# Token weights that travel with the rows, a packed low-rank B, and rings of four buffers in a routed feed-forward kernel

## The chip, the core and the metric

The kernel runs on one core of a Trainium2 chip. The metric is the device time of one execution in microseconds (us). The kernel before takes 1625.37 us, the median of three runs (1623.47 to 1626.22).

## What is computed

A long-convolution layer is followed by a mixture of experts (E = 8 experts, two per token, hidden width F = 128, with a low-rank path of rank 16 beside each). Only the second part is touched here:

```
scores = softmax(x @ G);  w = the two largest scores of a token, zero elsewhere
gated  = silu(x @ gate_w[e].T) * (x @ up_w[e].T)
out    = sum over e of  w[e] * (gated @ down_w[e].T + (x @ lora_A[e].T) @ lora_B[e].T)
x      = x + tanh(g_ffn) * out          # x here is layernormed on the way into the experts
```

There are 4096 tokens of 1024 values.

## The kernel before, in words

The program has three blocks, one after the other, with a barrier of all engines between them.

`attend` (to about 1011 us of the span) does the convolution, adds the residual, stores the result rows to `out`, stores the normalised rows to `normed` in DRAM, and splits all weights into a high and a low part that it stores in DRAM as `whi` and `wlo`. A tile of these holds 832 values per partition: 800 of the large matrices and, at the end, 32 (BQ) of the low-rank B.

`route_tokens` (about 1011 to 1064 us) chooses two experts for each token, sorts the 8192 choices by expert into 71 slots of 128 rows, and makes tables: `token` (which row of `normed` a slot's row is), `dest` (the row of `out` to which the result is added) and `weight_at` (where the token's weight lies in the DRAM array `token_weights`). SyncE (SP) loads the weights of experts 0 and 1 here and stores the token weights; GpSimd (POOL) issues the gathers of the first two slots.

`experts_on_slots` (from about 1064 us to the end) goes through the 71 slots in order. For each slot the tensor engine transposes the gathered rows (L1166), multiplies them by the expert's gate, up and A matrices (L1179 to L1181), turns the hidden values (L1206, L1207) and multiplies by down and B (L1195 to L1198, with `lora_b` in L1198). ScalarE (L1109) and VectorE (L1133) scale the two halves of the result by the token weight `wrow` and put them into `made`. `xt_ready` counts transposed slots, `d_ready` finished second products, `d_out` copied halves, `scattered` finished scatters (16 each).

POOL's program of this block is written out for all 71 slots. Its order sets the order of all indirect DMAs: for each slot a gather of rows three slots ahead (L796), the scatter of the slot before (L1062), and a gather of 128 token weights (L1052). A scatter is an indirect DMA that adds 128 rows of 4 KB to `out` in DRAM. Each one waits until the scatter before it has landed:

```
eng.wait_ge(d_out[0], k + 1)
eng.wait_ge(d_out[1], k + 1)
if k:
    eng.wait_ge(scattered, 16 * k)
```

`slot_rows`, `made` and `wrow` have two buffers each. A copy of slot k into `made` waits for the scatter of slot k - 2. Expert weights have two buffers too: SP loads expert x when expert x - 2 is done, first the three pieces of B (L777), then four pairs of `wt_hi` and `wt_lo` (L783), each pair issued when the one before has landed.

## Time and profile before

| | us |
|---|---|
| median of three runs | 1625.37 (1623.47 to 1626.22) |
| the profiled execution | 1619.27 |
| its span, from first to last instruction | 1617.5 |
| first instruction of the experts' block | about 1063.9 |
| first scatter issued | 1084.83 |
| last scatter issued | 1605.04 |

The page divides the span into 40 slices of 40 us; the experts' block is the last 14 of them. TensorE is 89% busy over the whole span, but that is mostly the first block. The chain of work that ended last is followed back from the last instruction, so in the experts' block it tells what sets the pace. In the chain, a piece named "DMA out<-made,dest" is a scatter from its issue on POOL to its landing; "issue" is time in which the engine waited for nothing the profile shows.

### The profile page before, as it was taken

The page shows a single profiled execution, that of the slowest core. Times are in us where ns is not written, and L with a number is a line of the kernel's source. Part 1 is how long each engine was busy: PE and PEld are TensorE (multiplying, and loading weights), DVE is VectorE, ACT ScalarE, POOL GpSimd, SP SyncE. Part 2 cuts the span into 40 slices and gives each one's busy share as a digit, 9 for nine tenths or more (in the row PEclk, how much of TensorE's full clock was granted, in tenths as well). Part 3 has the DMA queues.
Part 4 walks back from the last instruction along what each step waited for, and adds up shares of the span by engine and source line. Part 5 has one row for each costly group of instructions (what it writes and reads, how often), then busy time and mean ns, then how long its engine had stood idle before and what let it go on. Part 6 is the DMA issues. An engine that isn't in the chain of part 4 may idle for free. (4 is left out here: it accounts for less than half of the span.)

```text
span 1617.5 us, 32903 instructions
## 1 busy us (share of the span) xinstructions
PE 1438.4 (89%) x10482; PEld 1389.6 (86%) x10483; DVE 1141.3 (71%) x1770; ACT 774.1 (48%) x1359; POOL 1135.7 (70%) x765
## 2 busy tenths in 40 slices
PE   4999999999999999999999997369888897788883
PEld 4999999999999999999999996368778787788772
DVE  3999999999999999999999995834333343343331
ACT  5656566566566566566566561023233232233331
POOL 7988988988988988988988980325444454444442
PEclk9999999999999999999999997579999999999997
DMA  5776776776776676776676661636878977879674
GB/s 193 224 219 206 223 218 202 225 219 206 220 218 204 223 221 206 218 222 204 219 224 204 217 211 61 188 91 142 222 182 186 228 156 194 205 165 228 142 154 66
DMA packets 119819, 313.61 MB, mean 194 GB/s; under 512 B 31136, under 2 KB 31648, under 8 KB 119776
## 3 DMA queue, kind: packets, MB, share of 16 engines
q1 hardware_dynamic: 97072, 238.78, 47.5%
q0 software_dynamic: 22720, 74.50, 21.8%
q8 instruction: 14, 0.23, 0.1%
q14 instruction: 13, 0.11, 0.0%
HBM read 214.07 MB, written 99.68 MB: 194 GB/s over the span
## 5 line engine op out<-in xcount | busy, mean ns | idle before, releaser
L529 DVE TENSOR_REDUCE oT<-z 128x128 f32<-128x1280 f32 x256 | 380.5, 1486 | 7.8
L630 PE MATMUL Y<-kvhi,t_hi 128*128 128x288 f32 x1280 | 382.6, 299 | 0.0
L631 PE MATMUL Y<-kvlo,t_hi 128*128 128x288 f32 x1280 | 377.7, 295 | 0.0
L632 PE MATMUL Y<-kvhi,t_lo 128*128 128x288 f32 x1280 | 377.0, 295 | 0.0
L304 POOL TENSOR_TENSOR kvlo<-kv,kvhi 128x1152 fp32r<-128x1152 f32 x128 | 340.8, 2688 | 0.0
L1062 POOL DMA_INDIRECT out<-made,dest x71 | 113.9, 1604 | 241.6 <-DMA out<-made,dest 223.3
L287 POOL TENSOR_TENSOR kv<-cT 128x768 f32<-128x768 f32 x128 | 238.6, 1864 | 7.8 <-DMA cT<-in_c 7.8
L631 PEld LDWEIGHTS Y<-kvlo,t_hi 128*128 128x128 f32 x1280 | 240.9, 188 | 0.0
L632 PEld LDWEIGHTS Y<-kvhi,t_lo 128*128 128x128 f32 x1280 | 240.8, 188 | 0.0
L630 PEld LDWEIGHTS Y<-kvhi,t_hi 128*128 128x128 f32 x1280 | 240.6, 188 | 0.0
L512 DVE TENSOR_TENSOR z<-Y,qT 128x512 f32<-128x512 f32 x256 | 176.8, 691 | 50.4 <-PE Y L632 41.5
L1179 PE MATMUL GU<-wt_hi,xu_hi 128*128 x568 | 174.8, 308 | 0.0
L1181 PE MATMUL GU<-wt_lo,xu_hi 128*128 x568 | 168.1, 296 | 0.0
L1180 PE MATMUL GU<-wt_hi,xu_lo 128*128 x568 | 167.7, 295 | 0.0
L1125 DVE TENSOR_TENSOR xu_lo<-XU,xu_hi 128x1024 fp32r<-128x1024 f32 x71 | 86.9, 1225 | 108.2 <-ACT xu_hi L1088 99.6
L1166 PE MATMUL XU<-const_ident,slot_rows 128*128 128x128 f32 x568 | 83.1, 292 | 82.9 <-DMA slot_rows<-normed,token 71.8
L630 PE MATMUL Y<-kvhi,u_hi 128*128 128x288 f32 x512 | 155.0, 303 | 0.0
L632 PE MATMUL Y<-kvhi,u_lo 128*128 128x288 f32 x512 | 151.2, 295 | 0.0
L631 PE MATMUL Y<-kvlo,u_hi 128*128 128x288 f32 x512 | 150.9, 295 | 0.0
L1166 PEld LDWEIGHTS XU<-const_ident,slot_rows 128*128 128x128 f32 x568 | 67.0, 148 | 95.8 <-DMA slot_rows<-normed,token 50.0
L298 POOL TENSOR_TENSOR diff<-kv 128x576 f32<-128x576 f32 x64 | 92.1, 1438 | 80.3 <-ACT kv L348 80.2
L359 ACT CAST kvhi<-kv 128x1152 fp32r<-128x1152 f32 x128 | 140.9, 1151 | 0.3 <-POOL kv L290 0.3
(161 smaller groups left out, 3463.6 us busy)
## 6 DMA issues: line engine op xcount, KB each, us to landing
cT<-in_c SPq DMA_DIRECT2D x32, 768.0 KB, 8.1
t_hi<-khi SPq DMA_DIRECT2D x64, 384.0 KB, 3.7
t_lo<-klo SPq DMA_DIRECT2D x64, 384.0 KB, 5.0
u_hi<-kshi SPq DMA_DIRECT2D x64, 320.0 KB, 5.9
u_lo<-kslo SPq DMA_DIRECT2D x64, 320.0 KB, 6.9
x_nat<-in_x SPq DMA_DIRECT2D x32, 512.0 KB, 4.1
out<-x_new SPq DMA_DIRECT2D x32, 512.0 KB, 4.8
normed<-n SPq DMA_DIRECT2D x32, 512.0 KB, 7.5
```

The source lines that it names most:

```text
L287: nc.gpsimd.tensor_tensor(view(o, [[YC, NC // 2], [IB, ND - 1], [1, IB]], IB), view(cc, [[WR, NC // 2], [0, ND - 1], [1, IB]]), view(cc, [ ...
L304: nc.gpsimd.tensor_tensor(kvlo[h][:, c0:c0 + NC // 2, :], kv[:, c0:c0 + NC // 2, :], kvhi[h][:, c0:c0 + NC // 2, :].bitcast(F32), ALU.subt ...
L359: nc.scalar.copy(kvhi[h][:, c0:c0 + NC // 2, :], kv[:, c0:c0 + NC // 2, :]).then_inc(kvhi_done, 1)
L512: nc.vector.tensor_tensor(view(zz, [[ZC, 2], [2 * SK, ND], [2, IB]]), view(y, [[HALF, 2], [IB, ND], [1, IB]]), view(q, [[WR, 2], [0, ND], ...
L529: nc.vector.tensor_reduce(oT[p][:, 2 * r:2 * r + 2, h * IB:(h + 1) * IB], view(z[s][:], [[ZC, 2], [2, IB], [2 * IB, ZS], [1, 2]]), AX.XY, ...
L630: nc.tensor.matmul(out, w_hi[:, w], m_hi[:, c, :], start=start, stop=False)
L631: nc.tensor.matmul(out, w_hi[:, w], m_lo[:, c, :], start=False, stop=False)
L632: return nc.tensor.matmul(out, w_lo[:, w], m_hi[:, c, :], start=False, stop=stop)
L1166: mm = nc.tensor.transpose(XT[:, c * P:(c + 1) * P], xr[p][:, c * P:(c + 1) * P], ident[:])
L1179: nc.tensor.matmul(out, xt_hi[p][:, c, :], wh, start=c == 0, stop=False)
L1180: nc.tensor.matmul(out, xt_lo[p][:, c, :], wh, start=False, stop=False)
L1181: mm = nc.tensor.matmul(out, xt_hi[p][:, c, :], wl, start=False, stop=c == NC - 1)
```

## The change

- A row of `normed` is 1032 values (RW) in place of 1024. The last 8 hold the token's weights for the 8 experts, written by the DMA that wrote `token_weights`. The gather of a slot brings them along. A new VectorE instruction per slot (`row_weight`) multiplies these 8 by a 0/1 mask `own` of the slot's expert and sums them into `wrow`. POOL's 71 gathers of token weights, and `weight_at` and `found`, are gone.
- Low-rank B: SP copies the pieces of B out of `whi` and `wlo` into packed DRAM arrays `bhi` and `blo`, 16 copies of 512 pieces of 128 bytes, during routing. A load of B is then 16 rows of 4 KB in place of 512 pieces of 128 bytes.
- `slot_rows`, `made` and `wrow` have four buffers. POOL issues four gathers in the routing block, after the token weights have been stored, and then gathers four slots ahead. A copy into `made` waits for the scatter of slot k - 4. The scatters are as before, whole and one after the other.
- The engines' loops over slots run over four slots in place of two.

```diff
+RW = L + E
+NB = 4
+BACK = SLOTS // NB
...
+    def pack(self, eng, w_d, b_d, e):
+        part = bass.AP(tensor=w_d.tensor, offset=w_d.offset + NT // E * e * P * WT + WQ,
+                       ap=[[WT, P], [P * WT, NT // E], [1, BQ]])
+        to = bass.AP(tensor=b_d.tensor, offset=b_d.offset + e * R * L, ap=[[NT // E * BQ, P], [BQ, NT // E], [1, BQ]])
+        eng.dma_start(to, part).then_inc(self.packed, 16)
+
+    def load_b(self, eng, bhi_d, blo_d, e):
+        for n, d in enumerate((bhi_d, bhi_d, blo_d)):
+            eng.dma_start(self.lb[n * ST:n * ST + R, e % 2, :].bitcast(F32), d[e]).then_inc(self.landed, 16)
...
-        for n, d in enumerate((whi_d, whi_d, wlo_d)):
-            to = self.lb[n * ST:n * ST + R, e % 2, :].bitcast(F32).rearrange("r (m q n) -> r m q n", m=P // R, n=BQ)
-            part = bass.AP(tensor=d.tensor, offset=d.offset + NT // E * e * P * WT + WQ,
-                           ap=[[P // R * WT, R], [WT, P // R], [P * WT, NT // E], [1, BQ]])
-            eng.dma_start(to, part).then_inc(self.landed, 16)
...
+                V.tensor_tensor(keep.own[:], expert[:].rearrange("p (s o) -> p s o", o=1).to_broadcast([P, SG, E]),
+                                iota[:, 0:E].rearrange("p (o e) -> p o e", o=1).to_broadcast([P, SG, E]), ALU.is_equal)
                 eng.wait_ge(idx_done, 1)
...
             @block.sync
             def _(eng):
                 eng.wait_ge(weights.lb_zero, 1)
+                eng.dma_start(spare_d, normed_d[0:P, 0:L]).then_inc(spare_out, 16)
                 for e in range(2):
                     weights.load(eng, whi_d, wlo_d, e)
-                eng.dma_start(spare_d, normed_d[0:P, :]).then_inc(spare_out, 16)
                 eng.wait_ge(rt, at["weights"])
                 eng.dma_start(weight_d, wt[:]).then_inc(weight_out, 16)
+                for e in range(2):
+                    weights.pack(eng, whi_d, bhi_d, e)
+                    weights.pack(eng, wlo_d, blo_d, e)
+                eng.wait_ge(weights.packed, 64)
+                for e in range(2):
+                    weights.load_b(eng, bhi_d, blo_d, e)
+                for e in range(2, E):
+                    weights.pack(eng, whi_d, bhi_d, e)
+                    weights.pack(eng, wlo_d, blo_d, e)
                 eng.wait_ge(weights.landed, 2 * LANDED)
...
+                eng.wait_ge(weight_out, 16)
                 eng.wait_ge(token_done, 1)
-                for k in range(2):
+                for k in range(NB):
                     rows.gather(eng, keep, normed_d, k)
...
-                row_weights(0)
-                row_weights(1)
                 for k in range(SLOTS):
-                    if k == 0:
-                        eng.wait_ge(xt_ready, 1)
-                        rows.gather(eng, keep, normed_d, 2)
-                    if k + 3 < SLOTS:
-                        eng.wait_ge(xt_ready, k + 2)
-                        rows.gather(eng, keep, normed_d, k + 3)
+                    if k + NB < SLOTS:
+                        eng.wait_ge(xt_ready, k + 1)
+                        eng.wait_ge(wrow_done, k + 1)
+                        rows.gather(eng, keep, normed_d, k + NB)
                     if k:
                         scatter(k - 1)
-                        if k + 1 < SLOTS:
-                            row_weights(k + 1)
...
+                def row_weight(k, q):
+                    eng.wait_ge(xr_in[q], 4 * (k - q) + 16)
+                    if not (isinstance(k, int) and k < NB):
+                        eng.wait_ge(d_out[0], k - NB + 1)
+                        eng.wait_ge(d_out[1], k - NB + 1)
+                        eng.wait_ge(wrow_done, k - NB + 1)
+                    at = slice(k, k + 1) if isinstance(k, int) else bass.ds(k, 1)
+                    nc.vector.scalar_tensor_tensor(out=own_weight[q][:], in0=xr[q][:, L:RW], scalar=1.0,
+                                                   in1=keep.own[:, at, :].rearrange("p o e -> p (o e)"), op0=ALU.mult,
+                                                   op1=ALU.mult, accum_out=wrow[q][:]).then_inc(wrow_done, 1)
...
-                    eng.wait_ge(w_in[p], 8 * (k - p) + 16)
-                    if not (isinstance(k, int) and k < 2):
-                        eng.wait_ge(scattered, 16 * (k - 1))
-                    nc.vector.tensor_scalar(made[p][:, HALF:L], D[1][:], wrow[p][:, 0:1], None, ALU.mult).then_inc(d_out[1], 1)
+                    eng.wait_ge(wrow_done, k + 1)
+                    if not (isinstance(k, int) and k < NB):
+                        eng.wait_ge(scattered, 16 * (k - NB + 1))
+                    nc.vector.tensor_scalar(made[q][:, HALF:L], D[1][:], wrow[q][:, 0:1], None, ALU.mult).then_inc(d_out[1], 1)
```

POOL's instructions from the routing block into the first slots, before (L796 is the gather of rows, L1052 the gather of token weights, L1062 the scatter; the words in brackets are the semaphores that the instruction waits for):

```order
L796 DMA slot_rows<-normed,token 128x1024 [waits token_done]
L796 DMA slot_rows<-normed,token 128x1024
L842 UNCONDITIONAL_BRANCH
L1045 UNCONDITIONAL_BRANCH [waits barrier_Pool_Activation_PE_DVE_SP_gather]
L1052 DMA wrow<-token_weights,weight_at 128x1 x2
L796 DMA slot_rows<-normed,token 128x1024 [waits xt_ready3] x3
L1062 DMA out<-made,dest 4224x1024 [waits d_out1,d_out0]
L1052 DMA wrow<-token_weights,weight_at 128x1 [waits d_out1,d_out0]
L796 DMA slot_rows<-normed,token 128x1024 [waits xt_ready3]
L1062 DMA out<-made,dest 4224x1024 [waits scattered,d_out1,d_out0]
```

The same place in the changed kernel, where L807 is the gather of rows and L1077 the scatter:

```order
L807 DMA slot_rows<-normed,token 128x1032 [waits token_done,weight_out]
L807 DMA slot_rows<-normed,token 128x1032 x3
L853 UNCONDITIONAL_BRANCH
L1069 UNCONDITIONAL_BRANCH [waits barrier_Pool_Activation_PE_DVE_SP_gather]
L807 DMA slot_rows<-normed,token 128x1032 [waits wrow_done,xt_ready3] x2
L1077 DMA out<-made,dest 4224x1024 [waits d_out1,d_out0]
L807 DMA slot_rows<-normed,token 128x1032 [waits wrow_done,xt_ready3]
L1077 DMA out<-made,dest 4224x1024 [waits scattered,d_out1,d_out0]
```

Four gathers stand before the barrier in place of two, and between two scatters there is one gather in place of two.

SP at the end of the routing block and at the first later expert, before (L777 loads B, L783 the large matrices, L942 is a copy of 128 rows that fills spare output rows):

```order
L783 DMA wt_lo<-wlo 128x800
L942 DMA out<-normed 16x8192
L944 DMA token_weights<-wt 128x32x8 [waits rt]
L842 UNCONDITIONAL_BRANCH [waits weight_out,spare_out,weights_landed]
L1038 UNCONDITIONAL_BRANCH [waits barrier_Pool_Activation_PE_DVE_SP_release]
L1042 TENSOR_LOAD ends
L1042 ISA x2
L777 DMA lora_b<-whi 16x32x32 [waits d_ready]
```

And in the changed kernel from the store of the token weights on (L780 packs B, L785 loads it; the row pair of L780 comes six times in all after the loads, of which two stand here):

```order
L955 DMA normed<-wt 128x32x8 [waits rt]
L780 DMA bhi<-whi 512x1x32
L780 DMA blo<-wlo 512x1x32
L780 DMA bhi<-whi 512x1x32
L780 DMA blo<-wlo 512x1x32
L785 DMA lora_b<-bhi 16x1024 [waits packed]
L785 DMA lora_b<-bhi 16x1024
L785 DMA lora_b<-blo 16x1024
L785 DMA lora_b<-bhi 16x1024 x2
L785 DMA lora_b<-blo 16x1024
L780 DMA bhi<-whi 512x1x32
L780 DMA blo<-wlo 512x1x32
```

The copy to the spare rows has moved ahead of the weights, and the packing, a wait for its first four copies, the loads of B and twelve more copies stand between the store of the token weights and the barrier.

## Rows read from the trace of the kernel before

**Rows 1.** The page: the span, and the chain that ended last.
```profile
span 1617.5 us, 32903 instructions
...
DMA 28%; issue 4%; PE 1%; POOLq 0%; ACT 0%; DVE 0%; POOL 0%
```

**Rows 2.** The chain that ended last, 1080 to 1618 us: start, duration, what.
```profile
1084.83 6.16 DMA out<-made,dest
...
1127.28 7.46 DMA out<-made,dest
...
1329.20 10.06 DMA out<-made,dest
...
1354.63 1.87 issue
...
1453.36 6.43 DMA out<-made,dest
...
1496.79 1.56 issue
...
1512.77 6.27 DMA out<-made,dest
1519.85 6.25 DMA out<-made,dest
...
1576.82 6.35 DMA out<-made,dest
1583.99 6.67 DMA out<-made,dest
1591.48 6.08 DMA out<-made,dest
...
1598.38 5.84 DMA out<-made,dest
...
1605.04 1.57 POOL out L1062
```

**Rows 3.** Who waited for whom, 1080 to 1617 us: total, times, longest.
```profile
POOL out L1062 <- DMA out<-made,dest: 223.3, 67, 6.8
...
ACT made L1109 <- DMA wrow<-token_weights,weight_at: 55.6, 22, 6.2
```

**Rows 4.** TensorE in order of time, in the first slots: start, duration, operation.
```profile
1083.03 0.27 PE L1206 MATMUL HT<-const_ident,h 128*128 128x128 f32 x1
...
1088.97 0.27 PE L1206 MATMUL HT<-const_ident,h 128*128 128x128 f32 x1
```

**Rows 5.** POOL in order of time: start, duration, operation, idle before it.
```profile
1056.98 1.13 POOL L796 DMA_INDIRECT slot_rows<-normed,token  x1 [4.24 <-DVE token L931]
1058.42 0.96 POOL L796 DMA_INDIRECT slot_rows<-normed,token  x1 [0.30 <-issue]
1064.58 0.95 POOL L1052 DMA_INDIRECT wrow<-token_weights,weight_at  x1 [5.20 <-POOLq L842]
```

**Rows 6.** DMA between 1056 and 1066 us, busy tenths in 40 slices of 0.25 us.
```profile
DMA  0000000000099569999895789841000000000000
```

**Rows 7.** All engines in order of time, around and in the routing block.
```profile
1010.98 0.17 DVE L561 TENSOR_TENSOR logits<-XP,p_small 128x8 f32<-128x8 f32 x1 [3.94 <-ACT p_small L446]
1011.92 1.76 DVE L868 MEMSET lora_b<- 128x2048 f32 x1 [0.78 <-PEq L194]
...
1031.56 0.57 SPq L944 DMA_DIRECT2D token_weights<-wt  x1
...
1056.46 0.23 DVE L931 TENSOR_SCALAR token<-IDX 128x72 uint32<-128x72 f32 x1 [1.41 <-PE IDX L997]
```

**Rows 8.** DMA issues of the whole span: the last number is us to landing.
```profile
token_weights<-wt SPq DMA_DIRECT2D x1, 128.0 KB, 12.0
```

**Rows 9.** SP's issues of line 777: ns, minimum/median/maximum; first and last start.
```profile
L777 SPq DMA_DIRECT2D lora_b<-wlo x8: 609/637/2326, 1015.2 to 1454.0; - x8
```

**Rows 10.** SP in order of time, the first load of a later expert.
```profile
1127.09 1.33 SPq L777 DMA_DIRECT2D lora_b<-whi  x2
...
1135.35 0.36 SPq L783 DMA_DIRECT2D wt_hi<-whi  x1
```

More of the change, by code:

```diff
@@ L1088, in high, with slot @@
                     nc.scalar.copy(xt_hi[p][:], XT[:].rearrange("p (c n) -> p c n", c=NC)).then_inc(xhi_done, 1)
-                def slot(k, p, first=False, last=False):
+                def slot(k, q, first=False, last=False):
+                    p = q % 2
                     if not last:
@@ L1237, in _ @@
                 slot(0, 0, first=True)
-                slot(1, 1)
-                with eng.Fori(1, SLOTS // 2) as j:
-                    for p in range(2):
-                        slot(2 * j + p, p)
-                slot(SLOTS - 1, 0, last=True)
+                for q in range(1, NB):
+                    slot(q, q)
+                with eng.Fori(1, BACK) as j:
+                    for q in range(NB):
+                        slot(NB * j + q, q)
+                for k in range(NB * BACK, SLOTS):
+                    slot(k, k % NB, last=k == SLOTS - 1)
                 finish(SLOTS - 1, 0)
```

110 lines of the change are left out of this document (56 added, 54 removed).

## The prediction, made before the changed kernel was run

> **What bounds the kernel now.** I read the page first: of the whole span, 28% stands in the last chain as one kind of piece, the scatter to `out` [rows 1]. The chain by time shows where. From 1084.83 us on, nothing but scatters follow each other, 70 of them with their landings and the issue of the 71st at 1605.04 [rows 2]. A quiet scatter lands 6.25 to 6.27 us after its issue, and the next is issued 0.81 us after that (1512.77 + 6.27 to 1519.85), a period of 7.08 us [rows 2]. The 69 periods from the first issue to the 70th, 513.6 us, would be 488.5 at that pace, so 25 us are excess. The waits agree: POOL waited 223.3 us in 67 scatters for the one before, while ScalarE's 55.6 us of waiting for token weights lie beside this chain [rows 3]. TensorE could go faster: with rows present, one slot follows the other by 5.94 us (1083.03 to 1088.97) [rows 4]. So the experts' block is a serial chain of scatters, 1.1 us per slot slower than its compute. The change leaves these scatters whole and serial; only what disturbs them, and what precedes the first, can move.
>
> **Start of the chain: 4.1 us later.** Four gathers are issued before the barrier instead of two. The second started 1.44 us after the first and took 0.96 [rows 5]; two more, with the 0.30 between issues, cost POOL 2.5 us. But the next block begins only at 1063.9 (POOL's first instruction in it is at 1064.58, [rows 5]), 4.5 us after POOL's last gather was issued, while the barrier after the first block cost 0.78 [rows 7]. The DMA row fits better: the two gathers' data run from about slice 11 to slice 28, 1058.75 to 1063.1, and 0.8 us later the block starts [rows 6]. I take it that the block waits for the gathers to land. Four of them at 2.1 us each then end at 1067.15, and the start moves by 4.1 us. The bounds are 2.5 (issue alone counts) and 5 (each delayed like the first, with its ramp). The fill of the pipeline after it, 1064 to 1084.83, has the same work.
>
> SP is not last there, unless the packing is slow. The store of the token weights was issued at 1031.56 and took 12.0 to land [rows 7, 8], 1043.6; it now stands behind less. Then come four pack copies (3 us with landing), six loads of B and twelve more copies at an issue of 0.64 us, the median of the old 512-piece loads of B [rows 9]: 18 x 0.64 = 11.5, so SP is through at about 1058, nine us before the gathers. The gathers' new wait for the token weights is met 13 us early (1043.6 against 1056.98). The mask `own` lies in VectorE's 1.41 us of waiting before `token` [rows 7]; it is one operation on 576 values, which I estimate at under 1 us. If it didn't fit, it would cost what sticks out, at most 1 us.
>
> **Bubbles in the chain: 2.6 us less.** Three times POOL found the scatter before landed and the copy into `made` not done: issue pieces of 1.87 and 1.56 where 0.55 is normal [rows 2], and one of 0.85. That is 1.3 + 1.0 + 0.3. With four buffers the compute may be up to four slots ahead, and it gains 1.1 us per slot on the scatters, so it is. What is late next is always the scatter before. The gathers do not block POOL: rows of slot k + 4 are asked for when slot k is transposed and its weight made, both far in the past by then. The 71 new VectorE operations on 8 values lie in an engine that waits; nothing for them.
>
> **Loads of B: 2.9 us less.** The first load of a later expert keeps 512-piece transfers on the engines from 1127.09 to 1135.35, when the first large pair is issued [rows 10]. The scatter issued in it took 7.46 instead of 6.25. There are six such loads; the scatters issued nearest to them exceed 6.25 by 1.2, 1.1, 0.5, 0.2, 0.25 and 0.2 (first and last: 7.46 and 6.43, [rows 2]), together 3.4. The new loads are 48 rows of 4 KB against a scatter's 128; I leave them 0.5 in all. The bound is 0 if the disturbance stems from a load falling there at all. The remaining 19 us of excess come from the pairs of `wt_hi` and `wt_lo`, as large as before: the worst is the 10.06 us at 1329.20 [rows 2]. They will meet scatters at other phases, which I price at 0 with 4 us to either side.
>
> **Removed gathers of token weights, moved row gathers: 3.3 us less.** This term is the unknown one. Among the last scatters, those at 1576.82, 1583.99 and 1591.48 had a token gather behind them on the queue and no row gather: 6.35, 6.67 and 6.08; the one at 1598.38 had neither: 5.84 [rows 2]. The first three average 6.37, no better than the 6.25 with both, so a row gather costs a scatter nothing that shows. The last may be shorter because nothing is queued behind it, or because the compute had ended. The ends: -0.5 us for each of 66 scatters (5.84 against 6.35), or 33 us; and +0.3 (6.67 against 6.35), or 21 us, if the row gather, issued 1.3 us earlier in the place of the token gather, runs into the scatter's tail. I take -0.05, near the three rows with token gathers, as the new row gather stands exactly where they stood.
>
> The Trainium skill (DMA: Bandwidth & Descriptors, Two DMAs through the same engine are not ordered) says that descriptors of one queue start in order but are pipelined, so that an early gather may begin before the scatter's writes are finished. In rows 2 nothing separates this from noise; by it the term would be the +21 us end or a part of it.
>
> **Tail: 0.8 us less.** Compute ends two slots earlier against the scatters, so about two more of them run at 5.84 instead of 6.25.
>
> **Sum.** 4.1 - 2.6 - 2.9 - 3.3 - 0.8 = -5.5, on the profiled execution's 1619.3 (span 1617.5 and 1.8 around it): 1613.8. The median of the runs lies 6.1 above the profiled one, which gives 1619.9; I predict 1620. What a measurement can tell from no change is 0.2%, 3.3 us.
>
> **Rivals.**
>
> A, the token gathers held up every scatter. For it: 5.84 at the end. Against: 6.08 at 1591.48 with a token gather, so a quarter of a us at most is theirs. At -0.25 the term is 16.5 instead of 3.3, and the time is 1607.
>
> B, the row gather now rides on the scatter. It is issued right after the scatter instead of 1.3 us later, and its data run while late engines still write. From +0.13 us per scatter on the kernel is slower than before (5.5 + 3.3 = 8.8 over 66); at +0.25, 16.5 us, the time is 1620 + 3.3 + 16.5 = 1640. For it: both use the same 16 engines, and scatters with weight pairs beside them are the long ones. Against: the average with and without row gather behind is the same.
>
> C, packing holds the barrier. SP's slack is 9 us over 12 copies after the first loads, so it decides from 1.4 us per copy. At 2.33, the longest issue of a 512-piece load [rows 9], the twelve take 28 us, SP ends near 1079, the start moves by 16 instead of 4.1, and the time is 1632. The first such loads did show this length, with a full queue behind them; here the queue has been emptied by the wait for the first four.
>
> The Trainium skill (DMA: Bandwidth & Descriptors, Specifications) calls pieces under 512 bytes below line rate because of a read-modify-write, which speaks against 128-byte copies within DRAM. No row here shows such a copy; by that rule C's price holds.
>
> D, the change does not do what it says: disturbances only move. The bubbles stem from long scatters, and a large pair issued at once meets the scatter that B met before. Then 2.6, 2.9 and 3.3 vanish, and with the start 4.1 and the tail 0.8 the time is 1629.
>
> **How the numbers follow.** Forecast 0.50 (1612 to 1627, a few us for the phases of the pairs), A 0.17, B 0.13, C 0.07, D 0.13. Faster by over 0.2%: A, and 0.36 of the forecast's half, 0.53. Within 0.2%: 0.13 of the forecast, 0.03 of C and 0.08 of D, 0.24. Slower: B's 0.13, 0.04 of C, 0.05 of D and 0.01 of the forecast, 0.23. The range from 1604 to 1632 holds the forecast, most of A, D, half of C and the small end of B.
>
> **What the profile after would show.** The first scatter issued near 1089 instead of 1084.83, and DMA of four gathers before the block begins. Issue pieces between scatters all 0.55. Quiet scatters of 6.2; at 6.0 A is right, at 6.5 B. SP's twelve copies issued by 1060, or C. Still some scatters of 7 to 10 us beside the weight pairs, with an excess over the quiet pace near 19 us. The prediction is wrong if the quiet period changes by more than 0.1 us, or if the start moves by more than 6 us.

## The result, and the profile after

The changed kernel takes 1615.93 us (median of ten runs, 1610.10 to 1619.17) against 1623.03 (1619.71 to 1626.22) for ten runs of the kernel before on the same chip. The ratio is 0.9953, with an interval of 0.9939 to 0.9967: By this ratio it is 7.6 us less (7.1 by the two medians), where 5.5 were forecast. The profiled execution took 1613.66 us. The kernel before is faster here than in its first three runs (1623.03 instead of 1625.37), so the forecast median of 1620 is 4 us too high, although the gain is larger than forecast.

The page of the changed kernel, the lines that answer to [rows 1]:

```profile
span 1611.9 us, 33012 instructions
...
DMA 27%; issue 3%; PE 2%; POOL 0%; ACT 0%; POOLq 0%; DVE 0%; DVEq 0%; ACTq 0%
```

The chain that ended last, as in [rows 2] (start, duration, what), around the first scatter and around the first pair of large matrices:

```profile
1089.90 0.76 DVE made L1156
1090.71 0.79 issue
1091.49 6.23 DMA out<-made,dest
...
1127.18 6.19 DMA out<-made,dest
1133.44 0.55 issue
1134.01 0.19 issue
1134.20 6.12 DMA out<-made,dest
```

The experts' block is still a chain of 71 scatters, each waiting for the one before. The two profiled executions differ by 5.6 us of span. The first scatter's issue and the last one's cut this into three parts:

| us | before | after | difference |
|---|---|---|---|
| start of the span to the first scatter's issue | 1084.83 | 1091.49 | +6.66 |
| first scatter's issue to the 71st one's | 520.21 | 509.92 | -10.29 |
| 71st issue to the end of the span | 12.46 | 10.49 | -1.97 |

In the middle part, 70 periods of 7.08 us would be 495.6. So the excess over the quiet pace fell from 24.6 to 14.3 us. Of these 10.3 us, 2.7 are three gaps of the kernel before, in which a scatter was issued 1.12 to 2.15 us after the landing of the one before it, where 0.82 is usual; the changed kernel has none. Periods with no load beside them average 7.186 us before and 7.142 after, but one of the three gaps lies in such a period; without it the mean before is 7.15, the same as after. So some 7 us lie in the periods beside loads.

POOL's last scatter of the changed kernel:

```profile
1601.41 1.55 POOL L1077 DMA_INDIRECT out<-made,dest  x1 [5.35 <-DMA out<-made,dest]
```

The busy share of the DMA engines at the end, in 40 slices of 0.4 us. Before, from 1602 to 1618 us:

```profile
DMA  9999000000004984999980000000000000000000
```

After, from 1596 to 1612 us:

```profile
DMA  0907799993000000009888799970000000000000
```

The last data end at about 1610.4 before and 1606.8 after. The program runs on for 7.1 us behind them before, and for 5.1 after.

### The start

POOL of the changed kernel in order of time, the four gathers ahead of the barrier (compare [rows 5]):

```profile
1057.94 1.13 POOL L807 DMA_INDIRECT slot_rows<-normed,token  x1 [4.90 <-DVE token L944]
1059.37 0.96 POOL L807 DMA_INDIRECT slot_rows<-normed,token  x1 [0.30 <-issue]
```

The DMA row between 1056 and 1072 us, in slices of 0.4 us (compare [rows 6]):

```profile
DMA  0000000009679996799999899930000000000000
```

TensorE's first work of the block (start, duration, operation, idle before), first of the kernel before, then of the changed one:

```profile
1065.03 1.94 PE L1166 MATMUL XU<-const_ident,slot_rows 128*128 128x128 f32 x8 [8.60 <-issue]
```

```profile
1068.83 1.94 PE L1193 MATMUL XU<-const_ident,slot_rows 128*128 128x128 f32 x8 [12.12 <-issue]
```

The gathers' data run until about 1066.8, and TensorE begins 2.0 us behind them; in the kernel before the data ended at 1063.1, and it began 1.9 us behind. That is 3.80 us later, of which 0.96 is a later issue of the first gather. But from the first transposes to the first scatter the changed kernel takes 22.7 us and the old one 19.8, for the same 98 matmul records. The granted clock differs. In each row: the window from the first transposes to the first scatter, its length, then busy time and count of PE, PE's weight loads, VectorE, ScalarE and POOL, and then the clock (1.00 is 2.4 GHz, 0.50 is 1.2 GHz), the DMA share and GB/s. Before, and after:

```profile
1065.03:1084.83 19.80, 15.14 (x98) 14.18 (x99) 6.16 (x10) 7.01 (x12) 4.30 (x6) 0.82 0.28 81
```

```profile
1068.83:1091.49 22.66, 18.00 (x98) 17.01 (x99) 6.33 (x14) 6.99 (x12) 1.89 (x2) 0.70 0.17 48
```

In the kernel before the clock rose to 1.00 at about 1072.2 and stayed there through the fill. In the changed one it rose at 1078.8, fell back to 0.50 at 1082.2, after a stretch in which TensorE had been busy for 1.20 us, and rose again at 1085.6. The same work took 2.9 us more.

It is tempting to blame the longer idle time of TensorE before (12.12 us instead of 8.60). The profiles of the experiments below speak against it. The changed kernel with B unpacked had 12.37 us of idle time and filled in 19.87 us; the one with two early gathers had 9.60 and took 22.24:

```profile
1070.59:1090.46 19.87, 15.21 (x98) 14.22 (x99) 6.33 (x14) 7.00 (x12) 1.89 (x2) 0.82 0.17 49
```

```profile
1066.42:1088.66 22.24, 17.58 (x98) 16.58 (x99) 6.32 (x14) 7.01 (x12) 3.37 (x5) 0.72 0.32 96
```

Fourteen profiles fall into two groups. In seven (before, packed before, no B, B unpacked, no loads, no row gathers, halves) the fill takes 19.3 to 20.1 us at a mean clock of 0.81 or 0.82, after idle times of 8.6 to 13.0 us. In the other seven it takes 21.9 to 23.0 us at 0.70 to 0.72, after 9.4 to 13.0 us. All three profiles of the old start are in the first group; kernels with the changed start are in both. What decides is not shown. Whether the change makes the longer fill more likely stays open too: both profiles of the changed kernel itself have it, kernels with the same start do not.

### SP

SP's packing during routing, one line for the first copy, and one for the last; then SP's loads for the first later expert (L785 loads B, L794 the large matrices; compare [rows 10]):

```profile
1025.50 11.00 SPq L780 DMA_DIRECT2D bhi<-whi  x1
...
1051.19 0.64 SPq L780 DMA_DIRECT2D blo<-wlo  x1
...
1131.78 0.78 SPq L785 DMA_DIRECT2D lora_b<-bhi  x2
...
1136.79 0.36 SPq L794 DMA_DIRECT2D wt_hi<-whi  x1
```

The first copy's issue took 11 us, behind sixteen weight loads and the store of the token weights (that this is the reason is not shown). The other fifteen took about 0.64 each, and the last was issued 6.75 us before the first gather. Their landings, from the group of line 780 (least, median, most):

```profile
DMA to landing us min/median/max: 2.4/2.9/13.2
```

The Trainium skill (DMA: Bandwidth & Descriptors, Specifications) puts pieces under 512 bytes below line rate. Whatever the 128-byte copies paid for that, SP had the time for it here.

In the block itself the load of B is now issued in 0.78 + 0.42 us, and the first large pair follows 3.1 to 5.0 us after it, in all six cases; it was 7.2 to 8.3 in five of six before.

VectorE's new mask, and the wait that is left behind it (compare [rows 7]):

```profile
1055.25 0.75 DVE L941 TENSOR_TENSOR own<-expert,const_iota 128x576 f32<-128x576 f32 x1
1056.76 0.23 DVE L944 TENSOR_SCALAR token<-IDX 128x72 uint32<-128x72 f32 x1 [0.76 <-PE IDX L1018]
```

### The profile page after: what moved, and what is told of

Same layout as the page of the kernel before. It is cut to its first block and busy times, and to the rows that moved or that the text cites. A ratio compares the mean times of both kernels' runs of the same rounds, so it can differ in the third digit from the quotient of the medians.

```text
span 1611.9 us, 33012 instructions
## 1 busy us (share of the span) xinstructions
PE 1436.5 (89%) x10482; PEld 1387.0 (86%) x10483; DVE 1147.7 (71%) x1911; ACT 774.4 (48%) x1359; POOL 1066.8 (66%) x694
## 5 line engine op out<-in xcount | busy, mean ns | idle before, releaser
L1077 POOL DMA_INDIRECT out<-made,dest x71 | 112.6, 1586 | 317.5 <-DMA out<-made,dest 251.4
L518 DVE TENSOR_TENSOR z<-Y,qT 128x384 f32<-128x384 f32 x256 | 140.4, 548 | 0.0
```

What stands on the lines that cost most here:

```text
L518: nc.vector.tensor_tensor(view(zz, [[ZC, 2], [2 * IB, ND - 1], [2, IB]], 1), view(y, [[HALF, 2], [IB, ND - 1], [1, IB]], IB), view(q, [[WR ...
```

## The experiments

Ratios are to the kernel before, run on the same chip beside them. Its medians there are 1620.44 us (for two early, unpacked, packed before, halves), 1622.94 (with token gathers, no row gathers, no B, rings of two) and 1621.54 (changed again, no loads, pairs first, single loads). "First issue" and "chain" are the issue of the first scatter and the time from there to the issue of the 71st (in the two kernels with halves, to its second half), in the profiled execution.

| kernel | us | ratio (interval) | first issue | chain |
|---|---|---|---|---|
| before | 1623.03 | 1 | 1084.83 | 520.21 |
| changed | 1615.93 | 0.9953 (0.9939 to 0.9967) | 1091.49 | 509.92 |
| changed, again | 1611.17 | 0.9939 (0.9921 to 0.9957) | 1093.41 | 506.47 |
| two gathers early | 1609.13 | 0.9931 (0.9917 to 0.9945) | 1088.66 | 508.11 |
| changed, B unpacked | 1618.02 | 0.9989 (0.9977 to 1.0000) | 1090.46 | 508.32 |
| before, B packed | 1612.01 | 0.9956 (0.9939 to 0.9974) | 1085.55 | 508.62 |
| halves | 1569.47 | 0.9687 (0.9667 to 0.9708) | 1087.67 | 469.59 |
| changed, with token gathers | 1624.21 | 1.0004 (0.9992 to 1.0015) | 1092.39 | 520.68 |
| changed, no later row gathers | 1623.16 | 1.0001 (0.9984 to 1.0017) | 1092.21 | 516.95 |
| before, no later loads of B | 1620.94 | 0.9990 (0.9978 to 1.0002) | 1086.82 | 516.87 |
| rings of two | 1744.94 | 1.0749 (1.0725 to 1.0773) | 1090.44 | 640.63 |
| changed, no later loads | 1600.11 | 0.9872 (0.9854 to 0.9889) | 1089.70 | 497.85 |
| changed, pairs first | 1614.69 | 0.9961 (0.9949 to 0.9974) | 1092.74 | 511.92 |
| halves, single loads | 1571.26 | 0.9703 (0.9679 to 0.9727) | 1089.52 | 469.49 |

### Two gathers ahead of the barrier

```diff
-                for k in range(NB):
+                for k in range(EARLY):          # EARLY = 2
                     rows.gather(eng, keep, normed_d, k)
...
+                for k in range(EARLY, NB):      # first thing in the experts' block
+                    rows.gather(eng, keep, normed_d, k)
```

> The changed kernel with two row gathers ahead of the barrier; the other two are issued by GpSimd right behind it. The first scatter of the changed kernel is issued at 1091.5 us, 6.7 later than before. Theory: the block waits for the gathers to land (3.8 us) and the longer idle time of TensorE lets its clock fall again in the first slots (2.9 us), so both come back: first scatter near 1085.5, time 4 to 7 us below the changed kernel (ratio to before near 0.992). Rival: the later start comes from the packing or the wait for the token weights, and the first scatter stays near 1091.

Measured: 0.9931, first scatter at 1088.66. TensorE's first transposes are at 1066.42 after 9.60 us of idle time, 2.41 us earlier than in the changed kernel, and again 2.0 us behind the end of the gathers' data, at 1064.4. So two of the four gathers before the barrier cost 2.4 us of the start, and the block waits for their landing. The other half of the expectation fails: the first scatter was to come at 1085.5, with a clock that no longer falls after the shorter idle time. The fill took 22.24 us at a clock of 0.72, nearly as long as the changed kernel's. The run times agree in direction: 0.9931 against 0.9953 and 0.9939, whose intervals overlap.

### B in 512 pieces again, in the changed kernel

```diff
-            eng.dma_start(self.lb[n * ST:n * ST + R, e % 2, :].bitcast(F32), d[e]).then_inc(self.landed, 16)
+            to = self.lb[n * ST:n * ST + R, e % 2, :].bitcast(F32).rearrange("r (m q n) -> r m q n", m=P // R, n=BQ)
+            part = bass.AP(tensor=d.tensor, offset=d.offset + NT // E * e * P * WT + WQ,
+                           ap=[[P // R * WT, R], [WT, P // R], [P * WT, NT // E], [1, BQ]])
+            eng.dma_start(to, part).then_inc(self.landed, 16)
...
-                    weights.pack(eng, whi_d, bhi_d, e)
-                    weights.pack(eng, wlo_d, blo_d, e)
```

> The changed kernel with B loaded in 512 pieces of 128 bytes from the unpacked arrays, as before, and no packing. Theory (the loads of B disturb the scatters beside them): sum of the scatters' periods up by 3 us over the changed kernel's 509.9, to 513, ratio to before 0.997. Rival one (most of the 10 us won in the chain is B, through everything behind it): 520 and a ratio above 1.0. Rival two (the buffers won it, B nothing): 510 and 0.995.

Measured: 0.9989, so without packing nearly the whole gain is gone (0.9989 - 0.9953 = 0.36%, 5.8 us; 8 us against the 0.9939 of the second measurement). The profiled execution was this kernel's fastest (1611.0 us, against a median of 1618), so its chain of 508.32 is not typical. What it does show is the delay of the first large pair. SP at one later expert (L788 loads B, L797 the large matrices), and POOL's scatters beside it:

```profile
1376.12 1.28 SPq L788 DMA_DIRECT2D lora_b<-whi  x2
1377.44 0.64 SPq L788 DMA_DIRECT2D lora_b<-wlo  x1
1383.77 0.34 SPq L797 DMA_DIRECT2D wt_hi<-whi  x1
```

```profile
1376.61 1.59 POOL L1072 DMA_INDIRECT out<-made,dest  x1 [4.44 <-DMA out<-made,dest]
...
1384.25 1.59 POOL L1072 DMA_INDIRECT out<-made,dest  x1 [4.77 <-DMA out<-made,dest]
```

A load of B is released by the end of an expert's last second product, which mostly falls within half a microsecond of a scatter's issue. In three transfers of 512 pieces it needs 7.65 us here and ends about when the next scatter is issued. Packed, the pair follows after 3.1 us at this expert in the changed kernel.

### B packed in the kernel before

```diff
+    def load_b(self, eng, bhi_d, blo_d, e):
+        for n, d in enumerate((bhi_d, bhi_d, blo_d)):
+            eng.dma_start(self.lb[n * ST:n * ST + R, e % 2, :].bitcast(F32), d[e]).then_inc(self.landed, 16)
...
+                for e in range(2, E):
+                    weights.pack(eng, whi_d, bhi_d, e)
+                    weights.pack(eng, wlo_d, blo_d, e)
```

> The kernel before with nothing but the packed B (two buffers, token gathers kept). Theory: the six loads of B stop disturbing, chain 520.2 down by 3 to 517, start unchanged, ratio 0.998. Rival one (B is most of the win): chain near 511, ratio 0.994. Rival two (B nothing, the buffers everything): chain 520, ratio 1.0.

Measured: 0.9956. This part alone gives as much as the whole change, 7.1 us. The excess over the quiet pace is 13.0 us instead of 24.6, although the three gaps are still there. The token gathers, which this kernel keeps, show in the gaps and in the end, 12.3 us after the last issue; its quiet periods, 7.121 us, are no longer than the changed kernel's.

### No loads of B at all for the later experts

The kernel before, without them:

```diff
-        for n, d in enumerate((whi_d, whi_d, wlo_d)):
+        for n, d in enumerate(() if singly else (whi_d, whi_d, wlo_d)):
...
-            eng.wait_ge(self.landed, LANDED * e + 48)
```

> The kernel before without the loads of B for experts 2 to 7 (it leaves these loads out and uses the B of experts 0 and 1 again). It measures all that the loads of B cost, and with the packed version what 48 rows of 4 KB still cost. Theory (the loads of 512 pieces cost about 7 us in all): ratio 0.994 to 0.996, chain 509. Rival (what packing won is in part something else, such as the order in the routing block): ratio 0.998.

Measured: 0.9990, no difference that can be told (0.994 to 0.996 were expected). That is the decisive run against the prediction's third term: if the 512 pieces cost time by being there, this kernel would have to be at least as fast as the packed one. It is 0.34% slower. SP and POOL show why:

```profile
1130.17 0.35 SPq L783 DMA_DIRECT2D wt_hi<-whi  x1
```

```profile
1130.05 1.61 POOL L1062 DMA_INDIRECT out<-made,dest  x1 [2.96 <-DMA out<-made,dest]
...
1139.41 1.60 POOL L1062 DMA_INDIRECT out<-made,dest  x1 [5.21 <-DMA out<-made,dest]
```

Without B the first large pair leaves 0.12 us after a scatter's issue, and this scatter's period is 9.36 us instead of 7.08. It happens three times (phases 0.12, 0.04 and 0.27: periods 9.36, 9.31 and 8.79). In the other three the pair leaves 6.7 to 6.8 after the issue, and the next period is long (8.35, 9.54, 8.59).

I then took all pairs of ten profiles (before, changed twice, two early, unpacked, before packed, before without B, with token gathers, without row gathers, pairs first; 240 pairs), sorted by the time between the last scatter's issue and the pair's:

| pair issued after a scatter's issue, us | pairs | this period over 7.08 | next period over 7.08 |
|---|---|---|---|
| 0 to 1 | 12 | +2.27 | +0.06 |
| 1 to 2 | 8 | +0.96 | +0.76 |
| 2 to 3 | 77 | +0.18 | +0.47 |
| 3 to 4 | 69 | +0.40 | +0.50 |
| 4 to 5 | 32 | +0.88 | +0.36 |
| 5 to 6 | 20 | +1.64 | +0.10 |
| 6 to 7 | 8 | +0.67 | +1.24 |
| 7 to 8 | 10 | +0.83 | +0.86 |
| over 8 | 4 | +2.1 | +1.1 |

The next period often holds a pair of its own, so the last column is an upper bound of what this pair does to it. The rows from 4 us on need care too: a later pair leaves when the one before it has landed, which is then often in the same period, and a pair can leave at 8 us only where the period is already longer than 8. A first pair has no pair before it. All twelve of the first row are first pairs, and first pairs alone add 0.14 us at 2 to 3 us (17 cases), 0.03 at 3 to 4 (10) and 0.09 at 6 to 7 (6), there with 1.66 in the next period. So the same transfers add between 0.03 and 2.27 us to their own period, and the 1.64 of the row 5 to 6 is mostly that of pairs behind another (18 of 20). The first pairs of the kernel before left at 8.07, 7.68, 0.67, 0.35, 7.01 and 3.95; those of the changed kernel at 2.59, 2.54, 2.97, 4.90, 2.94 and 2.97. Over 7.08, the six periods in which they were issued exceed by 8.5 us before and by 1.0 after. With the period behind each it is 10.6 and 5.3, and 3.6 in the kernel before with packed B. These 5 to 7 us agree with the 5.8 to 7.1 that packing is worth by the run times. The pair and scatter around the changed kernel's first:

```profile
1136.79 0.36 SPq L794 DMA_DIRECT2D wt_hi<-whi  x1
```

```profile
1134.20 1.59 POOL L1077 DMA_INDIRECT out<-made,dest  x1 [4.14 <-DMA out<-made,dest]
...
1141.14 1.59 POOL L1077 DMA_INDIRECT out<-made,dest  x1 [4.07 <-DMA out<-made,dest]
```

A period of 6.94. The packed load of B works as a short delay line: released near a scatter's issue (in five of six cases), it holds the first pair back by 3 us, to where a pair disturbs least.

### The large pairs first, B last

This tests that reading by taking the delay line away in the changed kernel, with no work left out:

```diff
-            eng.wait_ge(self.landed, LANDED * e + 48)
...
-                    weights.load_b(eng, bhi_d, blo_d, x)
                     weights.load(eng, whi_d, wlo_d, x, singly=True)
+                    weights.load_b(eng, bhi_d, blo_d, x)
+                    eng.wait_ge(weights.landed, LANDED * x + LANDED)
```

> The changed kernel with the loads of experts 2 to 7 in another order: the four pairs of large matrices first, the three loads of packed B last. The same bytes in the same transfers. Theory (phase): what the packed B won is that the first large pair is issued about 3 us after a scatter's issue, behind the short wait for B, and not at the moment the second product ends, which falls with a scatter's issue. Now the first pair of each expert goes out within 1 us of a scatter's issue and costs it about 2.3 us in place of 0.6: chain up by 8 to 12 us, to 518 to 522, ratio 0.999 to 1.002. Rival (what counts is the size of the pieces of B, 4 KB now): unchanged, 510 and 0.995.

Measured: 1614.69 against 1611.17 for the changed kernel run beside it, 3.5 us more (expected were 8 to 12); with 8 and 6 runs the 95% interval of the difference is about 1 to 7 us, and the two ratio intervals overlap. The phases came as foreseen in part. Of the six first pairs two leave at 0.41 and 0.27, with periods of 9.41 and 9.43, three at 6.5 to 6.9, with next periods of 8.6 to 8.7, and one at 4.39. The pair with phase 0.27 and the scatter that it met:

```profile
1379.78 0.35 SPq L792 DMA_DIRECT2D wt_hi<-whi  x1
```

```profile
1379.51 1.59 POOL L1076 DMA_INDIRECT out<-made,dest  x1 [4.03 <-DMA out<-made,dest]
...
1388.94 1.59 POOL L1076 DMA_INDIRECT out<-made,dest  x1 [6.55 <-DMA out<-made,dest]
```

The direction holds, and the single periods show the mechanism; the size was forecast too high, since only two of the six pairs left within 1 us of a scatter's issue. With the period behind them, the six first pairs exceed 7.08 by 9.7 us, and by 3.9 in the changed kernel's second profile. The whole excess is 16.3 against 10.9, so 5.4 us in the two profiles and 3.5 in the medians.

### The changed kernel again

> The changed kernel itself once more, on the chip and in the rounds of its variants, as their yardstick. All theories: 0.994 to 0.997 of the kernel before. If it comes out near 1.0, the ratios of the second group of runs (token gathers put back, no row gathers) say nothing on their edits.

Measured: 1611.17, 0.9939. All six first pairs leave at 2.5 to 3.2 us, with periods of 7.0 to 7.3; the excess is 10.9 us.

### No loads for later experts

```diff
-                    weights.load_b(eng, bhi_d, blo_d, x)
-                    weights.load(eng, whi_d, wlo_d, x, singly=True)
...
-                    eng.wait_ge(weights.landed, LANDED * e + LANDED)
+                    eng.wait_ge(weights.landed, 2 * LANDED)
```

> The changed kernel without the loads for experts 2 to 7 (it leaves them out and computes with the matrices of experts 0 and 1). It measures all that loading costs the chain of scatters. Theory: the quiet period stays 7.1 us and only the excess goes, 12 to 14 us of the changed kernel: chain 497 to 499, ratio 0.986 to 0.988. Rival (the loads also slow the quiet scatters, through DRAM): chain below 490.

Measured: 0.9872, a chain of 497.85 us with an excess of 2.2 and a quiet period of 7.122. The two profiles of the changed kernel have excesses of 14.3 and 10.9, so the loads of six experts cost it 9 to 12 us (11 by the medians, 1600.11 against 1611.17), and nothing else of size disturbs the chain.

### The token-weight gathers, put back as a cost

The changed kernel, with 71 gathers of 128 values each that nobody uses, at the place in POOL's order where they were, and one more store of the token weights:

```diff
                     if k:
                         scatter(k - 1)
+                        if k + 1 < SLOTS:
+                            token_weights(k + 1)
```

> The changed kernel with the 71 gathers of 128 token weights put back as a cost only, into tiles that nobody reads, at their old place behind each scatter, so the row gathers move 1.3 us later again. Theory: a token gather lies in GpSimd's waiting and costs a scatter nothing: ratio 0.994 to 0.996 as the changed kernel. Rival A (each holds its scatter up by 0.05 to 0.25 us): 3 to 17 us slower than the changed kernel, ratio 0.997 to 1.005. Rival B (the earlier row gather is what costs): faster than the changed kernel by 3 us or more.

Measured: 1.0004, 8.3 us more than the changed kernel's 1615.93. The profiled execution was this kernel's slowest (1627.95 us, against a median of 1624.21). The quiet period in its profile is 7.27 us. In the four profiles with token gathers the mean is 7.19, 7.12, 7.20 and 7.27; in the seven without them it lies between 7.08 and 7.17, 7.13 in the mean. That looks like 0.06 per scatter, or 4 us. But half of it is the gaps: every kernel with token gathers has some, three of 2.15, 1.12 and 1.84 us in those with the old POOL program, two of 1.80 and 1.78 in this one. With these periods left out the two means differ by 0.04 us, with a standard error of 0.03. So what the token gathers show is the gaps (2 us here over the usual 0.82), and the end: from the last scatter's issue to the end of the span it takes 13.1 us, against 10.5 in the changed kernel. These are 4.6 us of the 8.3; the profile's first pairs at phases 1.01 and 5.63 (8.92 and 7.82) can account for the rest, which I did not separate.

### No row gathers after the first four

```diff
-                    if k + NB < SLOTS:
-                        eng.wait_ge(xt_ready, k + 1)
-                        eng.wait_ge(wrow_done, k + 1)
-                        rows.gather(eng, keep, normed_d, k + NB)
```

> The changed kernel without the row gathers after the first four (it leaves them out, later slots use the rows of the first four again). If a row gather on the queue costs its scatter nothing, the quiet period stays 7.1 us and the time falls only by what the gathers' data add in the load windows, 0 to 8 us. If a scatter with nothing behind it takes 5.84 us as the last ones do, the period is 6.65 and the time 30 us below the changed kernel.

Measured: 1.0001. This kernel moves 67 gathers of 0.5 MB less and is 7 us slower than the changed one. Its quiet period is 7.157, against 7.142 with them: a gather of rows behind a scatter costs the scatter nothing that can be told from profile to profile, which ends rival B. Its slowness is phase again: five of its six first pairs leave 0.13 to 0.69 us after a scatter's issue, and those periods are 9.44, 8.96, 9.01, 9.48 and 9.11. The load of B is packed here too. But it is issued 3.1 to 4.6 us after a scatter in this kernel and needs 3.3 to 4.3, which brings the pair to the next scatter's issue. The delay helps only where the load of B starts near a scatter.

### Rings of two

```diff
-NB = 4
+NB = 2
...
-                    eng.wait_ge(xr_in[q], 4 * (k - q) + 16)
+                    eng.wait_ge(xr_in[q], 8 * (k - q) + 16)
```

> The changed kernel with rings of two buffers for rows, results and weights (and so two gathers ahead of the barrier). Beside the kernel before with packed B alone (ratio 0.9956) it lacks only the token gathers. Theory: token gathers and the moved row gather are worth nothing, four buffers nothing either, so it lands where that kernel did or where the changed kernel with two early gathers did: 0.993 to 0.996, first scatter near 1085. Rival (the four buffers pay back the 7 us that the later start costs): the chain is 5 to 7 us longer than with four buffers, 515, ratio 0.999 or above.

Measured: 1.0749, 122 us slower; which misses what it was to test. Who waited for whom in this kernel (total, times, longest):

```profile
POOL slot_rows L807 <- DVE own_weight L1142: 228.8, 63, 8.6
...
POOL out L1077 <- DVE made L1156: 165.1, 54, 8.3
PE XU L1193 <- DMA slot_rows<-normed,token: 149.6, 69, 5.0
```

With NB = 2 a gather is issued only two slots ahead and waits until the token weights of the old rows are summed, while the kernel before gathered three slots ahead with two buffers. From a gather's issue to the copy of its slot into `made` 25 to 35 us pass, about three of its periods. Then the chain of scatters waits for compute, at about 9.2 us per slot. So the four buffers are needed by the new order of POOL's program, and the run does not tell what two buffers cost the old one.

### Halves: each scatter in two

The base is the changed kernel with two early gathers (0.9931). Each slot's 128 rows go out as two scatters of 2 KB rows, each on its own semaphore and behind its own half of `made`. A half waits only for the same half of the slot before:

```diff
+                    for c in range(2):
+                        eng.wait_ge(d_out[c], k + 1)
+                        if k:
+                            eng.wait_ge(scattered[c], 16 * k)
+                        eng.indirect_dma_start(out=rows_d,
+                                               out_offset=bass.IndirectOffsetOnAxis(ap=keep.halves[c][:, k:k + 1], axis=0),
+                                               in_=made[k % NB][:, c * HALF:(c + 1) * HALF], in_offset=None,
+                                               compute_op=ALU.add).then_inc(scattered[c], 16)
```

> The changed kernel with two early gathers, and each scatter cut into two of 512 columns (2 KB rows), each a serial chain of its own, so that one half's landing lies beside the other half's issue. If the chain is bound by the latency of one scatter (5.9 to 6.3 us from issue to landing, of which the data takes about 3.3), two chains of half size overlap and the period falls to what binds next: GpSimd, 2 x 1.6 + 0.94 and gaps, about 5.3 us, or compute, 5.9 us. Then 71 x 1.1 = 80 us less, near 1530 to 1545 us. Rival: the DMA engines spend the same 328 ns on a 2 KB row as on 4 KB, data per slot doubles to 6.5 us and the period is 7 or more: no gain or slower, up to 1640.

Measured: 1569.47, 0.9687. It beats both kernels, and the one with two early gathers by 39.7 us, but misses the forecast of 1530 to 1545. To the first half of the 71st scatter the chain takes 467.3 us for 70 slots, 6.68 each. Slots with no load issued in them take 6.2 in the mean, the others 7.4. POOL of this kernel, the second half of a slot, the gather of rows, and both halves of the next slot:

```profile
1108.48 1.55 POOL L1081 DMA_INDIRECT out<-made,halves  x1 [0.74 <-DVE own_weight L1150]
1110.34 1.01 POOL L809 DMA_INDIRECT slot_rows<-normed,token  x1 [0.30 <-issue]
1112.28 1.58 POOL L1081 DMA_INDIRECT out<-made,halves  x1 [0.93 <-issue]
1114.61 1.55 POOL L1081 DMA_INDIRECT out<-made,halves  x1 [0.75 <-DVE own_weight L1150]
```

And two windows, the first without loads of weights, the second with them (columns as above):

```profile
1100.00:1125.00 25.00, 25.00 (x178) 23.38 (x178) 12.19 (x30) 10.16 (x21) 16.42 (x12) 1.00 0.93 170
1130.00:1170.00 40.00, 40.00 (x281) 37.30 (x280) 19.40 (x47) 15.17 (x33) 22.86 (x17) 1.00 0.99 238
```

One half's landing and reissue lies under the other half's data. In the quiet stretch TensorE is busy without a gap, so there the scatters no longer set the pace (the pace of compute in [rows 4]). Beside weight loads the DMA engines are 0.99 busy.

### Halves with one large transfer at a time

```diff
-            if singly:
-                eng.wait_ge(self.landed, LANDED * e + 48 + 32 * (q + 1))
+                if singly:
+                    eng.wait_ge(self.landed, LANDED * e + 48 + 32 * q + (16 if d is whi_d else 32))
```

> The version with two half scatters, with each large transfer issued when the one before has landed, in place of pairs. In the version with halves the quiet slots run at the pace of compute (6.0 us) and 50 us lie in the load windows. Theory: 400 KB at a time collide less with a half scatter: 5 to 15 us below it, 1555 to 1565, ratio 0.960 to 0.965. Rival: the load takes longer and meets more scatters, no gain or up to 10 us slower, 0.969 to 0.975.

Measured: 1571.26, 0.9703, the same as with pairs. The gain of 5 to 15 us that was expected is not there: how the loads are cut makes no difference that these runs can tell.

## Why the prediction was right, and where its steps were not

The forecast of 1613.8 for the profiled execution met 1613.66. That is luck in part. By the profiles the start cost 6.66 us where 4.1 were forecast, the chain of scatters gave 10.3 where 8.8 were (bubbles, B and token gathers), and the end gave 2.0 where 0.8 were: errors of +2.6, -1.5 and -1.2 that cancel. None of the five terms is wholly what it was said to be.

**Start, +4.1.** The transposes came 3.8 us later, the block did wait for the gathers, SP and `own` were hidden (0.76 us of VectorE's wait were left). The step that failed is that the fill of the pipeline "has the same work", and so the same time: the same work took 2.9 us more at a lower granted clock, +6.66 in all. The changed kernel without later loads, whose start is the same, filled in 20.1 us, and the changed kernel's second profile in 22.4, so the change does not by itself bring this part.

**Bubbles, -2.6.** The three gaps are gone from the changed kernel's profile, but they were not waits for `made`. VectorE and POOL of the kernel before, at the copy and the scatter that stand around the longest gap:

```profile
1346.73 0.75 DVE L1133 TENSOR_SCALAR made<-DD,wrow 128x512 f32<-128x512 f32 x1 [1.21 <-DMA wrow<-token_weights,weight_at]
...
1347.27 1.60 POOL L1062 DMA_INDIRECT out<-made,dest  x1 [3.02 <-DMA out<-made,dest]
...
1356.72 1.61 POOL L1062 DMA_INDIRECT out<-made,dest  x1 [5.29 <-issue]
```

The copy was done 9.2 us before the scatter of 1356.72. So the reading of [rows 2] in the prediction was wrong. The same gaps (2.15, 1.12 and 1.84 us from landing to issue) stand in the packed kernel before and in the one without B, and before the same three scatters, the 37th, 50th and 56th, although their landings came at other times, up to 10 us apart. POOL's program is the same in these three kernels. The changed kernel with token gathers has two others (1.80 and 1.78 us, before the 29th and 55th). Of the kernels without token gathers and with whole scatters in four buffers only the one without row gathers has one (1.55 us). So the gaps go with the place in POOL's program, and not with a buffer or a transfer; what POOL waited for there is open.

**Loads of B, -2.9.** "The first load of a later expert keeps 512-piece transfers on the engines" is true and costs nothing (0.9990 without them). Packing is worth 5.8 to 7.1 us all the same, through the phase of the first large pair. The step that failed prices a load by its presence, and prices the phases of the pairs at 0. Rival D had a pair that, "issued at once meets the scatter that B met before". That is what happens with no B or with B last. With packed B, the 3 us until it lands are just enough.

**Token gathers, -3.3.** 0.05 us per scatter was taken. The quiet periods differ by 0.04 us before against after and by 0.06 over eleven profiles, but half of that is the gaps, which the prediction had counted under bubbles. Beyond them no effect on a scatter can be told (0.04, standard error 0.03). Rival A's 0.25 was too high. The row gathers cost nothing that can be told (7.157 against 7.142), as argued from [rows 2]; rival B falls.

**Tail, -0.8.** It was -2.0, and not for the reason given: the time lies behind the last scatter's data (7.1 us before, 5.1 after). It goes with the number of indirect DMAs in the program (last section), of which the change removes 71.

**Rival C.** Wrong: SP was through at 1051.2 although one issue took 11 us, since fifteen took 0.64.

**What the profile was to show.** The first scatter came at 1091.49, not 1089; the excess is 14.3, not 19; all gaps 0.55 and quiet scatters near 6.2 held, up to the 0.76 behind the first. The start's move of 6.66 us passed the 6 at which the prediction was to count as wrong: in the sum, the larger gain at the loads (-7 against -2.9) covered it. By the prediction's own sign one of its steps was wrong, and the time alone would not have told.

## What to carry to other kernels

Where a serial chain of scatters sets the pace, first split a scatter into two independent chains: 2.5% here (1609.13 to 1569.47 us, the same start), against 0.5% for the whole change, and 0.7% more (1611.17 to 1600.11) for leaving out all later loads. If bulk loads run beside such a chain, look at when in a scatter's period each leaves, before counting their bytes: removing a transfer can put the next one at a worse place, and two kernels here that did less were no faster. A gather moved ahead of a barrier moves the barrier. And where one execution of each kernel is profiled, look at the granted clock before a later start is put down to the change: it went with 2.9 us of 6.7 here, and other kernels with the same start did not have them.

## What the runs showed of the hardware

- An 800 KB pair of loads costs a 128 x 4 KB accumulating scatter's period 2.27 us when issued 0 to 1 us after it, and 0.18 us at 2 to 3 (12 and 77 cases; 0.14 for the 17 of these that are the first pair of an expert). The cause is not shown. The Trainium skill (DMA: Bandwidth & Descriptors, Queues, rings and completion order) says that each DMA engine takes turns between queues, a packet at a time. Such sharing would let a pair hold up a scatter; no run here shows the turns, and the rule has no time of issue in it.
- Two scatters of 2 KB rows in flight at once took 6.68 us per 128 rows with loads and all, where one of 4 KB rows after the other took 7.26 (508.11 / 70, two gathers early).
- A load of B in three transfers of 512 pieces of 128 bytes, issued within half a microsecond of a scatter, needed 7.2 to 8.3 us in five of six cases; in 48 rows of 4 KB it was 3.1 to 5.0.
- The fill of the pipeline, 98 matmul records, took 19.8 to 20.1 us where the granted clock rose once and stayed (mean 0.81 or 0.82, six profiles), and 22.2 to 22.7 where it fell back once (0.70 to 0.72, five profiles). Idle times of TensorE before it were 8.6 to 13.0 us in the first group and 9.6 to 13.0 in the second, so its length does not tell them apart.
- The time from the last scatter's data to the end of the span goes with the number of indirect DMAs that the program issued: 4.1 us for 75 (no later row gathers), 5.1 for 142 (changed), 7.1 for 213 (before), and 6.7 for 213 of the halves, which have no token gathers. The halves' DMA row from 1552 to 1568 us, in slices of 0.4 us, of a span of 1567.9:

```profile
DMA  9898194996009379919299900000000000000000
```

By the end of the last DMA packet the order is the same in all fourteen profiles: 4.2 us for 75, 4.7 to 5.0 for 142 (seven profiles), 6.5 to 7.3 for 213 (six). What is done in that time is not shown; it was never the aim of a run.
